# Flamingo-style gated block: the weight's scale on GpSimd, and the second half's scores inside q's projection

### What does this kernel compute?

```python
def fp4_quant_dequant(x):             # blocks of 16 along the last dimension
    xb = x.reshape(shape[:-1] + (shape[-1] // BLOCK, BLOCK))
    scale = jnp.maximum(jnp.max(jnp.abs(xb), axis=-1, keepdims=True) / 6.0, 1e-12)
    xn = xb / scale
    idx = jnp.searchsorted(_MID, jnp.abs(xn))
    return (_GRID[idx] * jnp.sign(xn) * scale).reshape(shape)

def fp4_linear(x, w):
    return jnp.einsum('bsk,nk->bsn', fp4_quant_dequant(x), fp4_quant_dequant(w))

x = x + jnp.tanh(g_xattn[0]) * xattn(layernorm(x), ctx, Wq, Wk, Wv, Wo)   # softmax over 77 keys
n = layernorm(x)
x = x + jnp.tanh(g_ffn[0]) * fp4_linear(silu(fp4_linear(n, w_gate)) * fp4_linear(n, w_up), w_down)
```

### What was edited?

VectorE no longer makes the weight's scale (`weight_scale`) for units 3 and later; GpSimd makes it, directly behind `w_q` of the unit before. VectorE's inverse of that scale moves from the end of a step to the next step, behind the first softmax maximum. On TensorE, q's projection, 12 matmuls in four quarters of three, is cut between the third and the last quarter, and the second half's scores are made there instead of behind the whole projection.

```diff
-            def weight_round(u, a, rstd_of=None):
+            def weight_round(u, a, rstd_of=None, scale_of_next=False):
...
                 wait_past(pool, wT_lo, u)
+                if scale_of_next:
+                    pool.wait_ge(w_amax_done, u + 2)
                 nc.gpsimd.tensor_tensor(blocks(w_q[:]), blocks(w_x[:]), block_scalars(w_out[:, a, :], WBLK), ALU.mult).then_inc(w_q_done, 1)
+                if scale_of_next:
+                    nc.gpsimd.tensor_scalar(w_scale[:], w_amax[:], 1 / 6, 1e-12, ALU.mult, ALU.max).then_inc(w_scale_done, 1)
...
-                weight_round(t + 1, 1 - a, t + 3 if norm else None)
+                weight_round(t + 1, 1 - a, t + 3 if norm else None, past(t, 1) and (not isinstance(t, int) or t + 2 <= TILES))
...
                 p_low(t - 1, 1)
                 softmax_max(t, 0)
+                if past(t, 2):
+                    weight_inverse(t + 1, 1 - a)
                 softmax_shift(t, 0)
...
                 weight_low(t)
                 weight_amax(t + 2, a, j + 1)
-                weight_scale(t + 2)
-                weight_inverse(t + 2, a)
...
-            def project_q(r, at=slice(0, D)):
-                n = 0
-                for c in range(KC):
+            def project_q(r, at=slice(0, D), chunks=range(KC)):
+                n = 3 * chunks.start
+                for c in chunks:
...
-                if at.stop == D:
+                if at.stop == D and chunks.stop == KC:
                     last.then_inc(q_ps, 1)
...
-                project_q(slot(a, Q_JOB))
+                project_q(slot(a, Q_JOB), chunks=range(0, 3))
                 score(t, a, 1, b)
+                project_q(slot(a, Q_JOB), chunks=range(3, KC))
```

### What does the profiler show before the change?

One profiled execution on the slowest core, in us unless ns is written; L12 is line 12 of the kernel. 1 busy time (PEld: TensorE's weight loads), 2 busy tenths in 40 slices (PEclk: granted clock), 3 DMA queues, 4 the chain that ended last, 5 costly groups with the idle time before them and its releaser, 6 DMA issues.

```text
span 1076.1 us, 19421 instructions
## 1 busy us (share of the span) xinstructions
PE 1008.0 (94%) x6372; PEld 535.9 (50%) x6372; DVE 909.7 (85%) x1544; ACT 533.2 (50%) x947; POOL 465.2 (43%) x659
## 2 busy tenths in 40 slices
PE   3878999999999797999999999999999999999998
PEld 3655555555555443444444444444444444444444
DVE  6889999999999768878888888888788878887867
ACT  4768888888888443333433343334333433343221
POOL 3668888878888433222222232233223222322120
PEclk9889999999999998999999999999999999999999
DMA  7766777777774211322232223222322232223213
GB/s 237 127 119 152 170 157 161 156 150 168 152 167 101 46 20 37 70 59 58 46 73 56 56 46 73 65 47 46 73 66 46 47 72 66 46 54 66 66 37 84
DMA packets 278867, 95.22 MB, mean 88 GB/s; under 512 B 262555, under 2 KB 265243, under 8 KB 278837
## 3 DMA queue, kind: packets, MB, share of 16 engines
q1 hardware_dynamic: 277925, 94.59, 41.1%
q10 hardware_dynamic: 912, 0.25, 0.1%
HBM read 21.71 MB, written 8.39 MB: 28 GB/s over the span
## 4 chain that ended last, share of the span: by engine, by line
PE 61%; DVE 1%; ACT 1%; POOL 1%; issue 0%; DMA 0%; SPq 0%; ACTq 0%; DVEq 0%; POOLq 0%
PE down_ps L1684 21%; PE up_ps L1661 20%; PE gate_ps L1661 20%; PE late_ps L1701 1%; DMA hTl<-h_l 0%; DVE h_neg L1500 0%; ACT squares L1346 0%; ACT z L1352 0%; DVE z_x L1456 0%; DVE h_x L1494 0%; POOL f_rstd L1293 0%; SPq L1247 0%; ACT h_h L1381 0%; ACT row L1342 0%; DVE z_amax L1442 0%
## 5 line engine op out<-in xcount | busy, mean ns | idle before, releaser
L1306 POOL TENSOR_TENSOR h_q<-h_neg,h_nscale 128x768 f32<-128x768 f32 (+1 forms) x62 | 99.8, 1610 | 323.4 <-DVE h_neg L1500 323.4
L1661 PE MATMUL gate_ps<-Fh,zTh 128*128 128x512 f16 (+1 forms) x384 | 139.4, 363 | 3.4 <-ACT silu L1369 2.3
L1369 ACT ACTIVATE silu<-gate_ps 128x512 f32<-128x512 f32 (+1 forms) x96 | 53.5, 557 | 178.5 <-PE gate_ps L1661 178.4
L1661 PE MATMUL up_ps<-Fh,zTh 128*128 128x512 f16 (+1 forms) x384 | 139.4, 363 | 2.1 <-DVE h L1477 2.1
L1661 PE MATMUL up_ps<-Fh,zTl 128*128 128x512 f16 (+1 forms) x384 | 139.4, 363 | 0.0
L1661 PE MATMUL gate_ps<-Fl,zTh 128*128 128x512 f16 (+1 forms) x384 | 139.4, 363 | 0.0
L1661 PE MATMUL gate_ps<-Fh,zTl 128*128 128x512 f16 (+1 forms) x384 | 139.4, 363 | 0.0
L1661 PE MATMUL up_ps<-Fl,zTh 128*128 128x512 f16 (+1 forms) x384 | 139.4, 363 | 0.0
L1477 DVE SCALAR_TENSOR_TENSOR h<-up_ps,silu 128x512 f32<-128x512 f32 (+1 forms) x96 | 62.1, 647 | 87.7 <-PE up_ps L1661 86.7
L1684 PE MATMUL down_ps<-Fh,hTh 128*128 128x512 f16 x341 | 130.0, 381 | 4.1 <-DMA hTl<-h_l 4.1
L1684 PE MATMUL down_ps<-Fl,hTh 128*128 128x512 f16 x341 | 130.0, 381 | 0.0
(11 more groups left out here) (222 smaller groups left out, 2484.6 us busy)
## 6 DMA issues: line engine op xcount, KB each, us to landing
w_raw<-in_units SPq DMA_DIRECT2D x33, 256.0 KB, 2.7
X<-in_x SPq DMA_DIRECT2D x32, 256.0 KB, 3.1
out_x<-X SPq DMA_DIRECT2D x32, 256.0 KB, 2.3
X<-in_Wk SPq DMA_DIRECT2D x2, 512.0 KB, 8.0
X<-in_Wq SPq DMA_DIRECT2D x2, 512.0 KB, 9.6
X<-in_Wv SPq DMA_DIRECT2D x1, 1024.0 KB, 10.6
X<-in_Wo SPq DMA_DIRECT2D x1, 1024.0 KB, 11.1
queries<-q_row SPq DMA_TRANSPOSE x64, 3.3
```

Source lines behind the costliest of these rows:

```text
L1306: nc.gpsimd.tensor_tensor(blocks(h_q[:, halves[i]]), blocks(h_neg[:, halves[i]]), block_scalars(h_nscale[:, half_blocks[i]], half_blocks[i ...
L1369: nc.scalar.activation(silu[:, i, 0:width(c)], gate_ps[i][:, 0:width(c)], ACT.Silu, scale=1 / (X_SCALE * W_SCALE)).then_inc(S["silu"], 1)
L1661: last = nc.tensor.matmul(dst[:, 0:width(c)].rearrange("p (u n) -> p u n", n=P), x[:, a, at], w[:, units + first:units + first + count, k, :],
```

### What were the times without the change?

| | |
|---|---|
| median of 3 runs | 1077.76 us (1077.31 to 1077.9) |
| profiled execution | 1077.89 us, span 1076.1 us, TensorE clock 0.986 granted |
| busy over the span: TensorE, VectorE, ScalarE, GpSimd | 1008.0, 909.7, 533.2, 465.2 us |
| busy in 120 to 200 us (attention): TensorE, VectorE, ScalarE, GpSimd | 73.83, 77.44, 68.73, 66.16 us of 80 |

### Did it help?

Run time went up by 1.5%.

| | before | after |
|---|---|---|
| median | 1077.83 us (1077.31 to 1078.03, 4 runs) | 1094.06 us (1092.04 to 1094.79, 4 runs) |
| ratio | | 1.0148, 95% interval 1.0131 to 1.0166 |
| span of the profiled execution | 1076.1 us | 1091.8 us |
| busy in 120 to 200 us: TensorE, VectorE, ScalarE, GpSimd | 73.83, 77.44, 68.73, 66.16 us | 70.35, 65.15, 64.56, 70.44 us |

A forecast was written before the change was run, and what follows sets the result against it. VectorE's queue was taken to set the attention stage's pace, with GpSimd's loop as second bound. Gains of 0.39 and 0.33 us, less 0.1 us for q, became 0.25 us over 29 to 30 tiles, 7.3 us: 1070.5 us (1065 to 1077).

The forecast's parts named there:

- gains only part of the 0.68 us: Attention stage, VectorE: without scale and inverse, `PTl` could come about 1.1 us earlier, but `PTh`'s end allows only 0.74 us.
- GpSimd's loop grows by 0.80 us: Attention stage: between `w_q` and the next division stand scale 0.30, VectorE's inverse 0.35 and two handoffs, estimated 0.15 us.
- 1.13 us of slack: GpSimd's waits in the attention stage before the change, 13.5 + 4.6 us in 16 tiles; 0.33 us would remain.
- VectorE gains 0.39 us a tile: Attention stage: 0.74 us taken ahead of `PTl`, while the inverse, 0.35 us, returns behind the next softmax maximum.
- the 0.1 us for q: Amount taken off the gain per tile because the moved scores delay q's projection, mostly hidden by ScalarE's copy of q.
- the bound of 0.33 us: What GpSimd lets the tile period shrink: 1.13 us of waiting against 0.80 us for scale, inverse and handoffs.
- The moved scores delay q's projection by 0.3 us: Attention stage: VectorE's second maximum starts without a wait; q's projection comes some 0.3 us later, mostly hidden by ScalarE's copy.
- The named way to a slower time: VectorE reaches the inverse 0.5 us after GpSimd's scale; GpSimd's loop costs 1.3 us, tiles grow 0.17 us, 1083 us; slower 0.11.
- the named wait: GpSimd waiting for VectorE's inverse, reached 0.5 us after the scale, behind a softmax maximum that waits for TensorE's scores.
- The feed-forward stage is untouched: Gated feed-forward stage: the change acts only in the attention stage and leaves this one as it was.

### Why was the prediction wrong?

**Main cause.** GpSimd became the engine that sets the pace, and VectorE blocks it. With the scale on GpSimd a tile takes 10.55 us instead of 9.88 us. GpSimd's addition of the residual to x starts just behind the start of VectorE's subtraction for the low part of x, and its variance behind that for the weight's low part; both subtractions read two tiles in SBUF. The residual and the variance take 1.72 and 0.59 us instead of 1.29 and 0.19 us, 0.84 us a tile. When the two subtractions were replaced by VectorE operations of the same length that read one tile in SBUF (their results are copies and not remainders), the changed kernel took 1074.5 us instead of 1094.1 us, and the kernel before took 1074.9 us with the same replacement. So the collisions with these two subtractions are the whole loss; without them the change is worth nothing either way.

Point by point:

- *VectorE sets the pace before, and gains only part of the 0.68 us because `PTh` isn't ready.* Right: VectorE was busy 77.44 of 80 us before, and after the change `PTl`, the low part of the softmax result, began 0.04 us after the high part `PTh` ended. But the 0.68 us of the scale were mostly a collision, not work: in all 16 tiles looked at that record ended within 0.05 us of the end of a GpSimd operation.
- *GpSimd's loop grows by 0.80 us (scale 0.30, inverse 0.35, handoffs 0.15) and has 1.13 us of slack.* This is the step that failed. Scale and round trip came to some 1.0 us: 0.32 us of operation, 0.08 us between records, and 8.9 us of waiting in 15 tiles, 0.59 us. The two handoffs around the inverse, for which the estimate had no row, were 0.24 us of this (0.59 - 0.35). That would still have fitted. The step took the durations of GpSimd's other operations from the trace before as if they were fixed; they grew by 0.84 us, and 1.0 + 0.84 = 1.8 us don't fit in 1.13 us. The difference, 0.7 us, fits the growth of the period (10.55 - 9.88 = 0.67 us).
- *VectorE gains 0.39 us a tile, of which 0.25 us shorten the tile, 7.3 us in all.* Wrong as well. With the two subtractions replaced in both kernels the change is worth 0.4 us, within the noise. VectorE then waited 7.5 us in 16 tiles for `PTh`, which the prediction counted, and 7.9 us in 15 tiles for TensorE's scores ahead of a tile's first maximum, which its gain didn't count; in the kernel before it stood idle 0.5 us ahead of either in the same 160 us. That this wait is what takes the gain was not tested by itself. The sum was loose too: less the 0.1 us for q, 0.39 us leaves 0.29 us and the bound of 0.33 us leaves 0.23 us, and not 0.25 us.
- *Why every tile collides.* The inverse ties the two queues together. In the trace after it starts at 200.78 us; VectorE reaches its subtraction 1.81 us later, behind a shift, an inverse and a product, and GpSimd reaches its residual 1.83 us later, behind the handoff, the division and `w_out`. Both distances come from the order of the queues, so the residual begins 0.02 to 0.17 us behind the subtraction and is long in every tile looked at (1.64 to 1.82 us). With the residual moved ahead of the division, and nothing else changed, residual and variance took 1.29 and 0.19 us again, and the kernel 1084.5 us.
- *The moved scores delay q's projection by 0.3 us, mostly hidden.* Wrong where VectorE sets the pace: with the scores moved alone the kernel took 1086.6 us, 10.16 us a tile, and VectorE waited 0.37 us a tile for ScalarE's copy of q. Nor did the second maximum need the move: with the scale moved alone all 14 waits of VectorE for scores, in 160 us, stood ahead of a tile's first maximum. In the whole change it doesn't show: with the scale moved alone the kernel took 1092.5 us, and the intervals overlap (1.0114 to 1.0154 against 1.0131 to 1.0166).
- *The named way to a slower time: VectorE reaches the inverse late.* The direction came true, the mechanism didn't: VectorE was early and waited for GpSimd's scale, 9.8 us in 15 tiles. With the two subtractions replaced the named wait did come, GpSimd waiting 12.3 us in 16 tiles for the inverse and VectorE 0.2 us for the scale, and at 1074.5 us it cost nothing.
- *The feed-forward stage is untouched.* Right: its first products start 14.8 us later, of 15.7 us that the span grew.

The Trainium skill states the rule behind the main cause. Its page "SBUF — State Buffer", section "Who interferes with whom", says that a VectorE instruction with two SBUF inputs contends with a GpSimd instruction that reads SBUF, one with at most one SBUF input, outside the 2-port performance modes, doesn't, and "Issue order, not op shape, decides who blocks." The traces agree: with two inputs the residual took 1.72 us behind VectorE's subtraction, with one input 1.29 us beside an operation of the same length, and in the kernel before, where the residual was first, VectorE's subtraction was the longer one (0.84 us on average against 0.68 us).

What stays open: how much of the loss each of the two collisions makes, as they were removed together; and what makes up the 6.4 us by which the kernel with the residual moved ahead is still slower than the one before. There GpSimd's `w_out` meets the subtraction instead and takes 0.61 us, not 0.30 us.

### What carries over to other kernels?

Before work moves between VectorE and GpSimd, list VectorE's operations that read two tiles in SBUF, and look where GpSimd's operations will start against them: a duration of either engine in the trace can hold a wait for the other. One tile is no safe sign either, as the scale here shows, which read one and still ended with GpSimd's operation. Slack on GpSimd is worth only what is left after the collisions, and a handoff between the two engines can lock their queues in phase, as here, so that a collision happens in every tile. A short record that seems long for its size (0.68 us for 128 x 32) is a sign that work isn't what it costs.

### What did the runs show of the hardware?

- A GpSimd operation of one element a partition that begins 0.06 us behind the start of a VectorE subtraction of two SBUF tiles ends with it, 0.05 us later: 0.67 us instead of 0.19 us. Begun 0.02 us behind a VectorE operation of the same kind with one operand in PSUM, it takes 0.19 us.
- A VectorE reduction over groups of one element makes a 128 x 512 float16 copy of a float32 tile in 0.67 us, as long as the subtraction, and GpSimd's residual beside it stays at 1.29 us.
- A single 0.32 us operation more on GpSimd, which waited 1.13 us a tile, made the kernel 5.6 us slower (1083.7 against 1078.1 us): VectorE's subtraction for the low part of x grew from 0.84 to 1.19 us.
- VectorE's scale, 128 x 32 from one tile, ended within 0.05 us of the end of a GpSimd operation that had begun before it, in 16 of 16 tiles. It took 0.68 us where it began 0.63 us behind that operation, and 0.62 us where it began 0.69 us behind.
